# Reordering the work between the experts of two layers, and ten idle TensorE products fewer ahead of the first ones

**Trace summary.** How to read it: one execution, slowest core, us unless ns; L and a number is a source line. 1 busy time by engine, 2 the same in 40 slices (tenths; PEclk the granted TensorE clock), 3 DMA queues, 4 the chain that set the end, 5 groups by cost and what they waited for, 6 DMA issues and landing times.

```text
span 815.9 us, 13940 instructions
## 1 busy us (share of the span) xinstructions
PE 741.5 (91%) x4954; PEld 653.0 (80%) x4954; DVE 590.4 (72%) x1038; ACT 487.1 (60%) x827; POOL 290.5 (36%) x293
## 2 busy tenths in 40 slices
PE   5898999977999999999999999997978998998984
PEld 5566776755999998999998999996756788897873
DVE  6776764575778868878777878685568767777747
ACT  2466666312667676767676867675264565777741
POOL 9566657202031231131231231221150036777540
PEclk9999999996999999999999999999887989999998
DMA  5000101115756757867768767762600267788838
GB/s 177 2 1 0 53 1 53 53 52 197 249 193 223 269 192 264 259 209 231 265 200 265 255 213 231 259 198 86 213 0 1 88 225 235 236 262 264 245 101 296
DMA packets 56374, 139.02 MB, mean 170 GB/s; under 512 B 6897, under 2 KB 25458, under 8 KB 56306
## 3 DMA queue, kind: packets, MB, share of 16 engines
q1 hardware_dynamic: 48818, 117.67, 43.6%
q0 software_dynamic: 7488, 20.46, 7.6%
HBM read 117.39 MB, written 20.71 MB: 169 GB/s over the span
## 4 chain that ended last, share of the span: by engine, by line
PE 60%; DVE 16%; DMA 7%; ACT 5%; POOL 5%; issue 4%; SPq 1%; POOLq 0%; DVEq 0%; ACTq 0%
PE ps L334 54%; DVE w_lo L1187 7%; DMA wr<-in_w1gu 6%; ACT w_hi L785 3%; POOL p_lo L690 2%; PE ps L2217 1%; DVE h_lo L1187 1%; PE ps L2173 1%; DVE x_a L1204 1%; DMA xnb<-y_d 1%; DVE x_all L1835 1%; POOL x_all L733 1%; POOL x_all L732 1%; SPq L567 1%; PE ps L2315 1%
## 5 line engine op out<-in xcount | busy, mean ns | idle before, releaser
L1187 DVE TENSOR_TENSOR w_lo<-wr,w_hi 128x1024 fp32r<-128x1024 f32 (+2 forms) x193 | 221.6, 1161 | 53.3 <-ACT w_hi L785 52.5
L785 ACT ACTIVATE w_hi<-wr 128x1024 fp32r<-128x1024 f32 (+2 forms) x193 | 191.9, 1000 | 32.3 <-DMA wr<-in_w 16.6
L334 PE MATMUL ps<-xe_hi,w_hi 128*128 128x256 f32 x600 | 172.2, 287 | 3.2 <-DVE xe_lo L1187 1.4
L334 PE MATMUL ps<-xe_hi,w_lo 128*128 128x256 f32 x600 | 169.8, 283 | 0.0
L334 PE MATMUL ps<-xe_lo,w_hi 128*128 128x256 f32 x600 | 169.8, 283 | 0.0
L709 POOL DMA_INDIRECT y_d<-ye,sca x39 | 42.3, 1085 | 278.1 <-ACT ye L940 273.6
L334 PE MATMUL ps<-w_hi,h_hi 128*128 128x256 f32 x422 | 124.4, 295 | 8.8 <-DVE h_lo L1187 6.4
L334 PEld LDWEIGHTS ps<-xe_hi,w_hi 128*128 128x128 f32 x600 | 114.9, 192 | 6.8 <-DVE xe_lo L1187 4.0
L334 PE MATMUL ps<-w_lo,h_hi 128*128 128x256 f32 x422 | 119.3, 283 | 0.0
L334 PE MATMUL ps<-w_hi,h_lo 128*128 128x256 f32 x422 | 119.2, 282 | 0.0
L334 PEld LDWEIGHTS ps<-xe_lo,w_hi 128*128 128x128 f32 x600 | 115.0, 192 | 0.0
(11 more groups left out here) (340 smaller groups left out, 1510.8 us busy)
## 6 DMA issues: line engine op xcount, KB each, us to landing
wr<-in_w SPq DMA_DIRECT2D x144, 512.0 KB, 4.4
wr<-in_w1gu SPq DMA_DIRECT2D x24, 512.0 KB, 4.7
wr<-in_w1d SPq DMA_DIRECT2D x24, 256.0 KB, 3.4
xn_d<-xnb SPq DMA_DIRECT2D x8, 512.0 KB, 3.5
wr<-y_d SPq DMA_DIRECT2D x8, 512.0 KB, 7.4
x_all<-in_x SPq DMA_DIRECT2D x4, 512.0 KB, 5.9
xm_d<-xnb SPq DMA_DIRECT2D x4, 512.0 KB, 3.0
xnb<-y_d SPq DMA_DIRECT2D x4, 512.0 KB, 5.5
```

Source lines behind the costliest of these rows:

```text
L334: return nc.tensor.matmul(out, w, x, start=start, stop=stop, skip_group_check=True)
L785: return s.activation(o, i, ACT.Copy)
L1187: return v.tensor_tensor(o, a, b, ALU.subtract)
```

**Timings so far.**

- median of 3 runs: 820.02 us (817.8 to 820.57)
- profiled execution: 817.6 us, span 815.9 us
- TensorE busy: 741.5 us (91%)
- VectorE busy: 590.4 us (72%)
- ScalarE busy: 487.1 us (60%)
- GpSimd busy: 290.5 us (36%)
- mean granted TensorE clock: 0.965
- chain that ended last: TensorE 60%, VectorE 16%, DMA 7%, ScalarE 5%, GpSimd 5%

**Reference program.**

```python
x = x + _L0_xattn_ref(_layernorm(x), ctx, ctx, ...)     # 2 x 1024 tokens, 256 wide, 77 keys
x = x + _L0_ffn_ref(_layernorm(x), ...)                 # 8 experts, hidden 1024, top 2
x = x + _L1_xattn_ref(_layernorm(x), ctx, ctx, ...)     # one head of 256
x = x + _L1_ffn_ref(_layernorm(x), ...)                 # 8 experts, hidden 256, top 2, and a shared one
...
def _L1_xattn_ref(q, k, v, Wq, bq, Wk, bk, Wv, bv):
    qp = q @ Wq + bq; kp = k @ Wk + bk; vp = v @ Wv + bv
    attn = softmax(qp @ kp.T / 16, axis=-1)
    return attn @ vp
def _L1_ffn_ref(x, gate_w, w1, w2, w3, w1s, w2s, w3s):
    scores = softmax(xt @ gate_w.T); top_scores, sel = top_k(scores, 2)
    ...
    out = (silu(xt @ w1s) * (xt @ w3s)) @ w2s           # the shared expert
    out = out.at[token_idx].add(out_routed)
```

**Change tried.** In the first stage, 12 idle products instead of 22 stand between the inverse tables and the first transposes, and the high and low halves of x for the first block are taken after the third weight block instead of after the second. In the middle, VectorE splits the first group's attention weights before it computes the third group's shift, and finishes the first group's residual before the fourth group's statistics. GpSimd computes the third group's root between the two additions of the fourth group. TensorE turns the first group's weights before it computes the second group's scores. In the second half, the last group's second statistics come before the third group's normalisation, its normalisation before the third group's low half, its transposes before the third group's logits and into banks 2 and 3 of their own; both parts of `shared(0, 1)` follow the last logits. Two calls on ScalarE are swapped in each of two places.

```diff
--- before.py
+++ after.py
@@ -365,7 +365,7 @@
 
         def banks_turned(g):
 
-            return 6 if g < 2 else 4
+            return 6 if g < 2 else 4 if g == 2 else 2
 
         def slot_of(u):
 
@@ -724,13 +724,16 @@
                     pool.wait_ge(f0["y_st"][t % 2], moved(t - 2))
                 scatter(t, y0_d, f0, COL[t], 0, SPAN[t])
 
-            def add_experts(g):
+            def add_expert(g, c):
 
                 pool.wait_ge(yl_in[g], 32)
                 pool.wait_ge(nm_ok, 2)
                 x2g = x_all[:, g * GT:(g + 1) * GT, :]
-                link(nc.gpsimd.tensor_tensor(x2g, x2g, landed_last(g, 0), ALU.add))
-                nc.gpsimd.tensor_tensor(x2g, x2g, landed_last(g, 1), ALU.add).then_inc(x2_ok, 1)
+                ins = nc.gpsimd.tensor_tensor(x2g, x2g, landed_last(g, c), ALU.add)
+                if c:
+                    ins.then_inc(x2_ok, 1)
+                else:
+                    link(ins)
 
             def root_of(n, k, gr):
 
@@ -740,9 +743,11 @@
 
             root_of(na, "a", 0)
             root_of(na, "a", 1)
-            add_experts(2)
-            add_experts(3)
+            add_expert(2, 0)
+            add_expert(2, 1)
+            add_expert(3, 0)
             root_of(na, "a", 2)
+            add_expert(3, 1)
             root_of(na, "a", 3)
             for gr in range(NG):
                 root_of(nb, "b", gr)
@@ -993,7 +998,7 @@
 
             for b in range(NB0):
                 w0_hi(0, b)
-                if b == 1:
+                if b == 2:
                     x_hi0(0)
             for t in range(T0):
                 (single0, pair0)[SPAN[t] - 1](t)
@@ -1095,16 +1100,16 @@
             normed_hi(0)
             weigh(2)
             biased(3)
+            turned_hi1(2)
             copy_logits1(0)
-            turned_hi1(2)
             weigh(3)
             turned_hi1(3)
             normed_hi(1)
             copy_logits1(1)
             normed_hi(2)
             exponents(r1, 0)
+            normed_hi(3)
             copy_logits1(2)
-            normed_hi(3)
             copy_logits1(3)
             scaled(0, 0)
             exponents(r1, 1)
@@ -1732,10 +1737,10 @@
             keyed_lo(1)
             statistics1(na, "a", 2)
             top_of1(1)
+            turned_lo1(0)
             shift_of(2)
-            turned_lo1(0)
+            residual1(0)
             statistics1(na, "a", 3)
-            residual1(0)
             shift_of(3)
             turned_lo1(1)
             statistics1(nb, "b", 0)
@@ -1755,13 +1760,13 @@
             normed_lo(1)
             statistics1(nb, "b", 2)
             residual1(3)
+            statistics1(nb, "b", 3)
             normalise1(2)
             keep_logits1(1)
-            statistics1(nb, "b", 3)
             dve.wait_ge(lg_ok, NG + 2)
             exceed(r1, 0)
+            normalise1(3)
             normed_lo(2)
-            normalise1(3)
             choose_first(r1, 0)
             normed_lo(3)
             keep_logits1(2)
@@ -2162,7 +2167,7 @@
             invert(r0, 0, 2)
             pe.wait_ge(ws_ok, 1)
             mm(ps[:, 7, 0:E], ones[:, :], wsum[:, :], True, True).then_inc(ws_mm, 1)
-            idle_products0(22)
+            idle_products0(12)
 
 
             def transpose0(t):
@@ -2306,10 +2311,8 @@
                 pe.wait_ge(nb["xn"], NG + g + 1)
                 if g == 1:
                     pe.wait_ge(lg_ok, NG + g)
-                if g == 2:
+                if g >= 2:
                     pe.wait_ge(x3_ok, GT * NG)
-                if g == 3:
-                    pe.wait_ge(nb["lo"], KC * (NG + g))
                 for c in range(KC):
                     for j in range(GT):
                         ins = T.transpose(ps[:, banks_turned(g) + c, j * P:(j + 1) * P], xnb[:, g * GT + j, c * P:(c + 1) * P], ident[:, :])
@@ -2360,8 +2363,8 @@
             turn_centred(1)
             scores_back(0)
             idle_products1(5)
+            turn_weights(0)
             scores1(1)
-            turn_weights(0)
             scores_back(1)
             idle_products1(4)
             values1(0)
@@ -2385,13 +2388,12 @@
             logits_back(1, 1, 7)
             turn_normed1(2)
             shared(0, 0)
+            turn_normed1(3)
             logits1(2)
-            turn_normed1(3)
             logits_back(1, 2, 7)
-            shared(0, 1, (0,))
             logits1(3)
             logits_back(1, 3, 7)
-            shared(0, 1, (1,))
+            shared(0, 1)
             count(r1, 6, 0)
             idle_products2(6, 5)
             count(r1, 6, 1)
```

**After the run.** The edit hardly moved the run time (+0.45%).

| | before | after |
|---|---|---|
| median, 19 runs each | 817.75 us (814.47 to 820.57) | 821.62 us (817.63 to 824.96) |
| profiled execution | 817.6 us, span 815.9 us | 819.6 us, span 817.9 us |
| ratio to before | | 1.0045, 95% interval 1.0029 to 1.006 |
| TensorE, VectorE busy | 741.5, 590.4 us | 734.7, 592.1 us |
| mean granted TensorE clock | 0.965 | 0.969 |

The kernel became 0.45% slower: 0.0045 x 817.75 = 3.7 us. The median of before had been 820.02 us over three runs and is 817.75 us over nineteen.

The account below looks back on a forecast made before the run. Chains of waits run through the three touched stretches, so their gains or losses move the end nearly one to one. 820.0 less 1, plus 1, a sum of 0; predicted 819.7 us, between 816.2 and 823.0.

Parts of the forecast that it names:

- the likeliest case: Whole kernel: time within 0.3% of before, chance 0.48; faster by over 0.3% had 0.27, slower 0.25.
- First half of the middle: forecast 0: Middle, first half: split weights 1.5 to 2.2 us sooner, statistics now behind the residual, next split at about the same time; sum 0.
- The step that failed: TensorE's clock, the largest uncertainty: where it falls after the new gaps decides 2 to 3 us either way.
- Second half: forecast 1 us lost: Middle, second half: last group's transposes sooner, but normalisation waits and shared products move behind the last logits; 1 us lost.
- The part of the reasoning on the shared products: Middle, second half: six shared products, 1.5 us, move behind the last logits, ahead of the counts.
- the wait for the third group's normalisation: Middle, second half: normalising the third group waits for 2 us of statistics.
- First stage: forecast 1 us gained: First stage: transposes 2.3 to 3.5 us sooner, first gated product possibly 2 us sooner; 1 us gained, 2.5 at best.
- the second step that failed: First stage: ScalarE's copy of x stands behind the third block's late-issued load, so TensorE waits longer at a low clock.
- The forecast's terms: First stage 1 us gained, middle's first half 0, middle's second half 1 us lost; sum 0.
- the way to a slower time: First tile's gate products at 1.2 GHz and a second clock drop in the middle: 823.5 us.

**Why the prediction was wrong.**

The changed kernel took 821.62 us for 817.75, 0.45% more (0.29 to 0.6%). The forecast was 819.7 us with 816.2 to 823.0 around it, set against a median of 820.02 us; the time lies in the range, but the likeliest case, within 0.3% and if anything faster, was not what came.

**The main cause is the middle, in two places.** With the first half of its reordering alone the kernel took 0.26% more than before, with the second half alone 0.19%, and with the first stage's part alone 0.04%, which is within that run's noise (-0.2 to +0.27%). The three sum to 0.49%, for 0.45% measured; each is known to about 0.2%. In the traces the two places are the third group's scores, which ran at half clock (1.34 us), and the expert counts, for which TensorE came late (1.32 us).

**First half of the middle: forecast 0, measured +1.3 us.** The forecast let the first group's split weights come 1.5 to 2.2 us sooner and the statistics and the root, now behind the residual, take it back. That held: the first split came 1.66 us sooner, the second 0.22 us, and the third group's scores started 0.23 us sooner. Even this was the slow clock of the kernel before: in the one profile of the old order whose first values ran at 2.4 GHz, that with the first stage's change alone, the second split came 11.67 us behind the first row maximum, for 12.26 to 12.28 with the new order. The step that failed was to leave TensorE's clock out of this term and to put it aside as 2 to 3 us either way. The new order removes TensorE's idle time ahead of the first group's values and makes a new one, 2.35 us, ahead of the second group's. Before, the clock was at 1.2 GHz during the first group's values, and the step behind them, the second split, waited 0.53 us; now it was low during the third group's scores, whose products took 0.63 us each for 0.39. The next row maximum stands behind these scores: it waited 1.74 us for TensorE, for 0.17 before. From the row maximum of the first group's attention scores to that of the third's it took 20.87 us for 19.53, 1.34 more, and 20.8 to 21.2 us in each of the three kernels that had this order and nothing in the gap. With nine idle products in the gap the first half alone ran its scores at 2.4 GHz, took 19.30 us for this stretch, and as a whole 0.9995 of before for 1.0026 (each to about 0.002, on two chips). It was not a matter of more low clock: from the first row maximum to the last logits the mean granted clock was 0.80 before and 0.87 after. What counted was which products were hit.

That the slow scores cost the time is shown; that the new gap alone decides where the clock falls is not. In the changed kernel with the same nine products the clock still fell within the scores (20.54 us), and with the first stage's change alone, whose middle is that of before, these scores ran at 1.2 GHz in the profiled execution too (20.83 us). So they were slow in three of three kernels with the new order and an empty gap, in one of two with the gap filled, and in one of three with the old order, from one profile of each. The Trainium skill, "TensorE: Matmul & The Clock Gate", Part 1, says that the chip's watch on activity does not start with the kernel, so that the moment of a clock change varies from run to run. The traces are in keeping with this, since three kernels whose first half of the middle is the same text had their low stretch at two different places; two profiles of one and the same kernel, which would show it, there are not. With the first stage's change alone no second low stretch followed: from the third row maximum to the last logits it took 28.55 us for 30.93, more than any reordering here gave or took.

**Second half: forecast 1 us lost, measured +1.1 us.** The part of the reasoning on the shared products is shown. Six of them behind the last logits, 1.4 us of TensorE, made the counts late: VectorE waited 0.98 us for them, and from the last logits to the found rows (VectorE's table of which tokens each expert block gathers) it took 18.00 us in both kernels with this order and its six idle products, and 16.66 to 16.69 us in all four without it. Taking the six idle products between the counts away gave 1.06 us of it back (16.94). The forecast rightly named the wait for the third group's normalisation as well: TensorE stood 4.20 us for it, for at most 2.20 us with the old order, and then ran the first seven of the twelve shared products at 1.2 GHz, 4.14 us for all twelve. What the last group's earlier transposes gave stays open. From the third row maximum to the last logits it took 30.73 us for 30.93, but the kernel before spent some 13 us of this stretch at 1.2 GHz (mean granted clock 0.78); with this half changed it took 30.1 to 30.9 us in four kernels, with it as before 28.55 to 31.23, by where the clock was low. So the agreement of 1 us with 1.1 owes something to luck: with this half changed alone the same two stretches lost 0.48 us, while the time, 0.19% more, allows 0 to 3.2 us.

**First stage: forecast 1 us gained, measured about 1 us lost.** The forecast had let the transposes start 2.3 to 3.5 us sooner; on average they came 2.3 us sooner behind the found rows (8.5 us for 10.8). It had also seen that x would stand behind a load that is issued only when the gathered rows have landed, and had weighed that too lightly: this is the second step that failed. TensorE stood 3.66 to 3.89 us ahead of the first tile in each of the four kernels with this part, for 1.41 us in each of the four without, so that the tile began no sooner (12.9 us behind the found rows for 12.8). Its first product then took 0.58 us for 0.39 and those behind it 0.41 for 0.28, until the clock rose after some 5 to 6 us, and the tile's 96 products took 14.00 us for 13.09. From the found rows to the first scatter it was 34.63 us on average over the four with it (34.31 to 35.03) and 33.57 us over the four without (33.38 to 34.02): 1.05 us. The time of this part alone (1.0004) neither shows nor excludes it.

**The sum.** From one profile of each: 0.60 + 1.34 - 0.20 + 1.32 = 3.06 us of 3.7 us. The forecast's terms were -1, 0 and +1. In both that it had wrong the same thing was missing: what TensorE's clock does behind the new gap, and which products run there. The forecast had named slow products of the first tile and a second drop in the middle as the way to a slower time, 823.5 us, but outside its terms. The second layer's experts add nothing that can be put down to the change: from the found rows to their last scatter it took 128.03 us before, 128.97 after, and 127.2 to 129.2 us in the other six kernels, with and without each part.

**What to carry to other kernels.**

When a reordering moves TensorE's idle time, look at what stands behind the new gap: in this kernel gaps of 2.35 to 4.20 us were followed by products at half speed, at once or up to 2.1 us after TensorE had started again, cheap where little waits for them and 1.3 us dear where the next step does. Filling the gap helped in one of two tries. Idle products and filler work are part of the schedule: work that moves behind the last input of a chain has to be paid for with the filler that was there, here six products for six. And where parts cost 0.1 to 0.3% each and runs differ by 1%, compare spans between landmarks in several traces: where the clock held, a span repeated to a few hundredths (16.66 to 16.69 us) and the times did not. Where the clock can fall in it, a span moves by as much as 2.4 us (28.55 for 30.93) with no change in its part of the kernel, and several profiles of each kernel are needed.

**What the runs showed of the hardware.**

- A VectorE instruction on four elements in each of 128 partitions took 1.09 us for 0.16. It is the shift of the third group, which reads two operands in SBUF; in the timeline of the changed kernel it started while GpSimd was in an addition, and ended with it:

```profile
598.24 2.39 POOL L732 TENSOR_TENSOR x_all<-x_all,h_lo 128x1024 f32<-128x1024 f32 x1
...
599.55 1.09 DVE L1663 SCALAR_TENSOR_TENSOR nm<-mv_a,rs_a 128x4 f32<-128x4 f32 x1
```

598.24 + 2.39 = 600.63, and 599.55 + 1.09 = 600.64. It took 1.07 to 1.09 us in all five kernels with GpSimd's second addition behind the root, and 0.16 us in the three without. The Trainium skill, "SBUF — State Buffer", "Who interferes with whom", says that a VectorE instruction with two SBUF inputs and a GpSimd instruction that reads SBUF exclude each other, and that the later one waits for the other's end; the trace agrees. So the root's earlier place gave its user next to nothing: from the start of the first row maximum to the end of the shift it took 7.38 us before (601.79 + 0.16 - 594.57) and 7.32 us after (600.64 - 593.32).
- The granted clock fell at different moments around gaps of nearly the same length. With the first half of the middle alone it fell 1.2 us after a gap of 2.37 us had ended, with TensorE busy again (just before the product at 608.58 above). In the kernel before, with a gap of 2.47 us ahead of the first group's values, it fell inside the gap (mean granted clock 0.78 from 601.6 to 602.1 us and 0.50 from there), and the first product behind it already took 0.58 us. With the first stage's change alone the gap at that place was 2.44 us, the twelve products behind it ran at full speed, and the clock fell 2.1 us after its end.
